# Products of the identity on TensorE in the rounds of the mixing layers that run fewer than four parts

### What does this kernel compute?

```python
def reference(x, ctx, mask, ...):
    x = L0(x, ctx)          # token shift, low-rank mixing, then a recurrence per head of 8:
                            #   out = r_t . (u * k_t v_t + s);  s = k_t v_t + w_t * s
                            # group norm, gate, Wo, and a squared-relu feed-forward part
    x = L1(x, ctx, mask)    # attention with 16 heads of 16 over the context, Wo, tanh(gate)
    x = L2(x, ctx)          # content/style attention over 64 channels, products with 64x64 weights
    x = L3(x, ctx, ctx)     # two cross-attentions and the feed-forward part
    return x
```

### What does the change do?

`weave` takes a function `idle`, which TensorE calls after each step that a running part has taken from TAKE, in the rounds written out (0 to 3 and 8 to 10; in the loop over rounds 4 to 7 `n` is no int). In rounds 8 to 10 it makes three products of the 128x128 identity with itself into bank A0, in rounds 0 to 2 into bank C0, in round 3 nothing. No step reads them. The wait in rounds 8 to 10 is for the last reading of bank A0 by part a's last turn.

```diff
-        def weave(eng, name, parts, after_first=None):
+        def weave(eng, name, parts, after_first=None, idle=None):
...
                 for p in TAKE[name]:
                     if p in running:
                         next(running[p], None)
+                        if idle and isinstance(n, int):
+                            idle(n)
...
+            def keep_busy(n):
+
+                if n >= TURNS:
+                    bank = A0
+                    pe.wait_ge(AA.sem, AA.at(TURNS - 1, "decay e"))
+                elif n < BEHIND["c"]:
+                    bank = C0
+                else:
+                    return
+                for _ in range(3):
+                    mm(ps[:, bank, 0:P], eye[:], eye[:])
...
-            weave(pe, "tensor", {"a": part_a, "r": part_r, "b": part_b, "c": part_c}, widen_heads)
+            weave(pe, "tensor", {"a": part_a, "r": part_r, "b": part_b, "c": part_c}, widen_heads, keep_busy)
```

### Where does the old version spend its time?

How to read it: one execution, slowest core, us unless ns; L and a number is a source line. 1 busy time by engine, 2 the same in 40 slices (tenths; PEclk the granted TensorE clock), 3 DMA queues, 4 the chain that set the end, 5 groups by cost and what they waited for, 6 DMA issues and landing times.

```text
span 1778.2 us, 37007 instructions
## 1 busy us (share of the span) xinstructions
PE 1595.6 (90%) x15408; PEld 1342.9 (76%) x15408; DVE 1067.6 (60%) x1797; ACT 699.8 (39%) x1185; POOL 361.7 (20%) x360
## 2 busy tenths in 40 slices
PE   6778988888988875699999999998999989999898
PEld 3556665666666653588998999987889979999787
DVE  3677888788788852455544544457554444445664
ACT  2334444444535453333332333354333333333532
POOL 2441514243241310301110111011101110140000
PEclk9988999999899886899999999999999999999999
DMA  6000000000000010100000000000000001000000
GB/s 189 7 7 7 7 13 1 13 0 12 0 6 6 1 46 1 60 2 31 31 28 6 31 31 31 2 31 31 1 31 31 31 12 68 31 1 2 1 25 24
DMA packets 25965, 39.56 MB, mean 22 GB/s; under 512 B 11648, under 2 KB 20704, under 8 KB 23264
## 3 DMA queue, kind: packets, MB, share of 16 engines
q1 hardware_dynamic: 25824, 37.46, 6.4%
HBM read 35.36 MB, written 2.10 MB: 21 GB/s over the span
## 4 chain that ended last, share of the span: by engine, by line
PE 54%; DVE 3%; ACT 1%; issue 1%; DVEq 1%
PE ps L1297 32%; PE ps L1338 10%; PE ps L1323 4%; PE ps L1406 3%; PE ps L1438 2%; PE ps L1312 1%; DVE h_lo L1593 1%; PE ps L1305 1%; DVE h_hi L1591 1%; DVE xn L1584 0%; ACT xn L1483 0%; DVEq L1592 0%; DVE v L1629 0%; DVE xres L1612 0%; DVE st L1571 0%
## 5 line engine op out<-in xcount | busy, mean ns | idle before, releaser
L1612 DVE TENSOR_TENSOR xres<-ps,xres 128x1024 f32<-128x1024 f32 x64 | 78.4, 1225 | 275.5 <-PE ps L1338 275.5
L1495 ACT ACTIVATE c_hi<-ps,hb 128x512 fp32r<-128x512 f32 x128 | 81.1, 685 | 267.9 <-PE ps L1323 267.9
L1270 POOL CAST w_hi<-early 128x2048 fp32r<-128x2048 f32 x15 | 28.5, 1900 | 736.4 <-PE ps L1338 730.5
L1297 PE MATMUL ps<-w_hi,ctx_hi 128*128 128x256 f32 x512 | 149.1, 291 | 1.3 <-ACT k3T L1513 1.3
L1338 PE MATMUL ps<-w_hi,c_hi 128*128 128x256 f32 x512 | 144.4, 282 | 6.6 <-DVE c_lo L1603 6.6
L1629 DVE TENSOR_TENSOR v<-ps,vb 128x512 f32<-128x512 f32 x128 | 87.8, 690 | 94.6 <-PE ps L1297 94.6
L1297 PE MATMUL ps<-w_lo,ctx_hi 128*128 128x256 f32 x512 | 144.0, 281 | 0.0
L1338 PE MATMUL ps<-w_hi,c_lo 128*128 128x256 f32 x512 | 143.9, 281 | 0.0
L1297 PE MATMUL ps<-w_hi,ctx_lo 128*128 128x256 f32 x512 | 143.8, 281 | 0.0
L1338 PE MATMUL ps<-w_lo,c_hi 128*128 128x256 f32 x512 | 143.8, 281 | 0.0
L1297 PE MATMUL ps<-h_hi,w_hi 128*128 128x512 f32 x256 | 110.0, 429 | 31.6 <-DVE h_lo L1593 15.1
(11 more groups left out here) (243 smaller groups left out, 4059.4 us busy)
## 6 DMA issues: line engine op xcount, KB each, us to landing
early<-in_w SPq DMA_DIRECT2D x16, 1024.0 KB, 4.9
early<-in_vrows SPq DMA_DIRECT2D x16, 256.0 KB, 5.0
cin<-in_ctx SPq DMA_DIRECT2D x8, 256.0 KB, 2.8
wsq<-in_sq SPq DMA_DIRECT2D x1, 2048.0 KB, 8.4
cinb<-in_ctx SPq DMA_DIRECT2D x8, 256.0 KB, 2.7
xn<-in_fc SPq DMA_DIRECT2D x2, 1024.0 KB, 9.3
out<-xres SPq DMA_DIRECT2D x4, 512.0 KB, 2.9
xres<-in_x SPq DMA_DIRECT2D x1, 1792.0 KB, 9.7
```

The lines of the kernel that those rows point to most:

```text
L1297: last = pe.matmul(out, a, b, start=n == 0, stop=n == len(every) - 1)
L1495: act.activation(c_hi[:, hd].rearrange("p (a x) -> p a x", a=2), ps[:, BC:BC + 2, hd * GT // 2:(hd + 1) * GT // 2], ACT.Identity, bias=hb[ ...
L1612: ve.tensor_tensor(xres[:, tiles(g), :], ps[:, BO:BO + 2, :].rearrange("p a (b x) -> p (a b) x", x=E), xres[:, tiles(g), :], ALU.add).then ...
```

### What were the times without the change?

| | |
|---|---|
| median of 3 runs | 1777.37 us (1775.37 to 1777.82) |
| the profiled execution | 1780.01 us, span 1778.2 us |
| granted TensorE clock, mean | 0.945 |
| TensorE (PE) busy | 1595.6 us (90%), 15408 instructions |
| TensorE weight loads (PEld) busy | 1342.9 us (76%) |
| VectorE (DVE) busy | 1067.6 us (60%) |
| ScalarE (ACT) busy | 699.8 us (39%) |
| GpSimd (POOL) busy | 361.7 us (20%) |

### What was predicted before the run?

Rounds 2 and 8 were taken as limited by TensorE almost as much as by hand-overs to VectorE. Surplus filler +49, bad placement +10 and clock -24 made +35 us: 1812 us, range 1788 to 1834.

### Did it help?

The edit cost 3.3% of the run time.

The changed kernel takes 1834.41 us, the median of four executions, against 1776.37 us before. Three of the four lie between 1833.58 and 1835.14, with a median of 1833.69; the fourth took 6971.51, and its cause was not looked into. Every ratio here leaves out executions more than 1.5% above the fastest of the same kernel. The ratio is 1.0326, 95% interval 1.0306 to 1.0346: 58 us slower.

What follows compares the result with a forecast made beforehand.

Steps and rivals of the forecast that it cites:

- bad placement: In the six filled rounds, filler in front of a step already due costs more than the surplus, perhaps 10 us.
- The price of a group: Behind each of 180 steps, three f32 products of 128 columns cost 0.61 us at the full clock, about 110 us.
- What idle time absorbs: TensorE's idle time in rounds 1, 2, 8, 9, 10 hides filler; perfectly filled, a surplus of about 49 us remains.
- What the clock gives back: Upper clock held in rounds 1, 2, 8 to 10 and attention's start saves some 32 us; about 24 us counted.
- The dips need not go.: Clock dips in the filled rounds may stay despite filler, so about 24 us were counted of some 32 us.
- The way to the other side: Gaps absorb filler, upper clock lasts from round 8 into attention: about 1768 us; faster by over 0.2% given 0.08.

### Why the prediction named the right side and the wrong size

The forecast was 1812 us, in a range up to 1834. The median of all four executions was 1834.41 us; without the one of 6971.51 us it was 1833.69. So the time lies at the very edge of the range, and the kernel lost 58 us where 35 were forecast. The sum of the forecast was 110 us of filler (the added products, in groups of three behind each of 180 steps), of which idle time would take 61 less 10 for bad placement, less 24 for the clock: 35 us. The direction held, and the three terms were the ones that decide; the step that failed most is the size of the first, the price of the filler, which was 137 us and not 110.

The main cause of the 58 us is that the filler occupies TensorE for 137 us, most of it in front of steps that were already due. With the filler in rounds 2 and 8 alone the kernel was 40 us slower than before, while the same three products at only the 37 places where TensorE had waited made it 9 us faster.

- **The price of a group, the step that failed most.** The forecast put three products at 0.61 us. It had read this off one stretch of products that follow each other in one shape at the upper clock. In place a group costs 0.59 to 0.77 us between steps on all rows, about 0.86 us between steps on 32 rows, 0.83 to 0.94 us ahead of a wait, up to 1.5 us at the lower clock, and 0.76 us in the mean: 137 us in all. With one product in place of three a group took 0.34 us in the mean. By these two means, an estimate, a product costs 0.21 us, near the 0.20 of the forecast, and each group 0.13 us besides. Over 180 groups that is about 24 of the 27 us that the forecast lacked.
- **What idle time absorbs.** The forecast let 51 us vanish; 41 us did (71 us of idle time in the six rounds became 30). A wait of 3.6 us in round 10 takes in one group of 0.9 and keeps 2.7 us, and 159 of the 180 groups stood ahead of a step that was due when they ended. Nor does idle time fill first: with one product in place of three the kernel was still 25 us slower than before. The forecast also let the 9 us of filler in round 0 vanish whole, without a word on it: round 0 became 2.7 us longer.
- **What the clock gives back.** 24 us were counted. The real products took 41 us less. Some 10 us of that are probably only step ends now counted with the filler: that is what they fell by with filler of 16 columns in the waits, where the clock hardly rose. Some 30 us are left for the clock, an estimate. A granted share of 0.88 means that 24% of the time was spent at the lower level, which is half of the upper; by this reckoning the time at the lower level fell from about 97 us to 28 us in the six rounds. So this term was a little too small, on the side that would have helped.
- **"The dips need not go."** The forecast argued this from a stretch of before, 140 to 150 us, where TensorE was never idle and the clock was 0.58. In the filled rounds the dips went: round 2 rose from 0.88 to 0.98. But rounds 3 to 7, without filler and with 54 us of idle time, had 0.93. What decides the clock between these cases is not shown.
- **The way to the other side.** It was put at 1768 us, by rounds 9 and 10 giving back more than the others lose. With filler in these two alone the kernel took 1774.86 us, ratio 0.9978, of which some 2 us are theirs. The gain exists, but the other rounds lose far more.
- **The terms together.** The price was 27 us too low, the absorption 10 us too high, and the real products took 17 us less than counted: 27 + 10 - 17 = 20, which leads from the 35 us of the forecast to the 55 us between the two traces.

The Trainium skill's page "TensorE: Matmul & The Clock Gate", section "The HAM clock gate", has the lower rate as the default state, released by activity. The trace agrees where filler of 128 columns stands in waits: round 10 rose from 0.52 to 0.84. But with filler of 16 columns behind every step TensorE was busy 97% of round 1 by the profile and was granted 0.58, so a high busy share in the profile did not bring the upper level here.

### What carries over to other kernels?

Filler that was to keep TensorE's clock up paid only where the engine waited: take the places from the timeline, wait by wait, and leave every step that is already due alone (here 180 groups cost 58 us and 37 of them gained 9 us). Price a filler product by what it takes between the steps it will stand between, weight load, tile shape and pipeline end included, and at the clock it will meet. And do not save on its columns: with 16 in place of 128 at the same 37 places the filler took as long, 33 us, and the gain was gone (1777.93 us against 1767.94).

### What did the runs show of the hardware?

- Granted clock and busy share part ways. With a product of 16 columns behind a weight load of 128, TensorE was busy 97% of a round at a granted clock of 0.58; with 128 columns at the same places, 95% busy, it had 0.95. How the number of columns enters was not measured further.
- f32 products of 16 and of 128 columns with a new weight load each take the same time at the upper clock, 0.59 us for six records, 98 ns each on average. At the lower level six of 16 columns take 1.14 us, 190 ns each, so what bounds them follows the clock too.
- Filler of short products can cost more than filler of long ones: behind every step of the six rounds, 171 us against 58 us. The real products took 287 us with the short ones and 193 us with the long ones, at a lower and at a higher granted clock.
